# Attention probabilities turned by a DMA transpose issued from ScalarE, with two PSUM banks for O

## The diff under test

The eight PE transposes of a unit and VectorE's copy of them go. ScalarE's queue issues one DMA transpose of a unit, 128x1024 bf16 (256 KB), from SBUF to SBUF, at the place where the PE transposes stood (behind group S+4). The product with V waits for that DMA, as do the exponentials two units on, which write the same source buffer. O alternates between PSUM banks 6 and 7, the first of which held the transposes. The first transpose of the normalised activations waits for the last O to be read, in place of the last copy.

```diff
-    ps_o = pbank(7)
+    ps_o = [pbank(6), pbank(7)]
...
+    pt_ld = [nc.alloc_semaphore(f"pt{i}_ld") for i in range(2)]
...
-        def p_transpose(u):
-            e.wait_ge(sem["pn_v"], u + 1)
-            if u >= 1:
-                e.wait_ge(sem["pte_v"], u)
-            for j in range(8):
-                mm = e.transpose(ps_t[0][:, j * 128:(j + 1) * 128],
-                                 pe_s[u % 2][:, j * 128:(j + 1) * 128],
-                                 idb[:, :])
-            mm.then_inc(sem["tp_t"], 1)
-
         def attn_out(u):
             half, t, hh = u // 8, (u // 2) % 4, u % 2
-            e.wait_ge(sem["pte_v"], u + 1)
-            if u >= 1:
-                e.wait_ge(sem["oev_a"], u)
+            e.wait_ge(pt_ld[u % 2], 16 * (u // 2 + 1))
+            if u >= 2:
+                e.wait_ge(sem["oev_a"], u - 1)
...
             if k == 0:
-                e.wait_ge(sem["pte_v"], NU)
+                e.wait_ge(sem["oev_a"], NU)
...
         def unit_exp(u):
             e.wait_ge(sem["max_v"], u + 1)
             if u >= 2:
-                e.wait_ge(sem["tp_t"], u - 1)
+                e.wait_ge(pt_ld[u % 2], 16 * (u // 2))
...
+        def unit_turn(u):
+            e.wait_ge(sem["pn_v"], u + 1)
+            if u >= 2:
+                e.wait_ge(sem["o_t"], u - 1)
+            e.dma_start_transpose(
+                pt_s[u % 2][:, :].rearrange("p (h q) -> p h q", h=8),
+                pe_s[u % 2][:, :]).then_inc(pt_ld[u % 2], 16)
...
             if G in S_AT:
                 unit_exp(S_AT[G])
+            if G in T_AT:
+                unit_turn(T_AT[G])
             if G in O_AT:
                 unit_oev(O_AT[G])
...
-        def unit_pt(u):
-            e.wait_ge(sem["tp_t"], u + 1)
-            if u >= 2:
-                e.wait_ge(sem["o_t"], u - 1)
-            e.tensor_copy(pt_s[u % 2][:, :], ps_t[0]).then_inc(sem["pte_v"], 1)
```

More of the change, by code:

```diff
@@ L364, in attn_out @@
                 mm = e.matmul(
-                    ps_o[(h % 2) * 64:(h % 2) * 64 + 64,
-                         (j % 4) * 128:(j % 4) * 128 + 128],
+                    ps_o[u % 2][(h % 2) * 64:(h % 2) * 64 + 64,
+                                (j % 4) * 128:(j % 4) * 128 + 128],
                     vt_ap(half, t, hh)[:, (h % 8) * 64:(h % 8) * 64 + 64],
@@ L443, in tensor_prog @@
                 scores(S_AT[G])
-            if G in T_AT:
-                p_transpose(T_AT[G])
             if G in O_AT:
@@ L566, in unit_oev @@
                     ot[half][:, hec * TH + t * 128:hec * TH + t * 128 + 128],
-                    ps_o[:, j * 128:(j + 1) * 128], AF.Identity,
+                    ps_o[u % 2][:, j * 128:(j + 1) * 128], AF.Identity,
                     bias=bvs[:, hec:hec + 1], scale=1.0)
@@ L812, in vector_prog @@
                 unit_max(S_AT[G])
-            if G in T_AT:
-                unit_pt(T_AT[G])
             if kind == "pj" and i == 31:
```

## The computation

```python
x = layernorm(x + attn(x))          # x: (4, 2048, 4096)
x = layernorm(x + ffn(x))           # x @ W.T + b, plus a 256-wide low-rank part

def attn(inputs):
    x = conv1d(inputs, conv_w, 3 taps, 4096 -> 3072) + conv_b
    q, k, v = split(x, 3)           # blocks of 128 tokens, then 16 heads of 64
    qh, kh, vh = q @ wq + bq, k @ wk + bk, v @ wv + bv
    scores = causal(qh / 8 @ kh.T)  # 128 x 128 in each block and head
    p = softmax(scores)
    o = p @ vh
    return (o @ wo + bo) @ proj_w + proj_b
```

## The kernel as it stood

| | |
|---|---|
| median of 3 runs | 1516.86 us (1515.42 to 1518.76) |
| the profiled execution, its own time | 1515.36 us |
| its span, slowest core (core 6) | 1513.8 us |
| spans of the 8 cores | 1499.9 to 1513.8 us |
| granted TensorE clock, mean of each core | 0.994 to 0.996 |
| busy: TensorE | 1460.9 us (97%) |
| busy: VectorE | 759.5 us (50%) |
| busy: ScalarE | 277.3 us (18%) |
| busy: GpSimd | 143.1 us (9%) |
| chain that ended last, by engine | PE 84%, DMA 10%, DVE 2%, ACT 1% |

### One profiled run, no edit

The page is one execution under the profiler, slowest core; times in us unless marked ns, Lnnn a source line. Parts: engine busy times, 40 slices in busy tenths (PEclk is TensorE's granted clock), DMA queues, the critical chain, the costliest instruction groups (busy, mean ns, idle before and its releaser), DMA issues.

```text
span 1513.8 us, 20093 instructions; the slowest of 8 cores (1499.9 to 1513.8 us)
## 1 busy us (share of the span) xinstructions
PE 1460.9 (97%) x7200; PEld 667.8 (44%) x7200; DVE 759.5 (50%) x1289; ACT 277.3 (18%) x735; POOL 143.1 (9%) x255
## 2 busy tenths in 40 slices
PE   5899999999999999999999899999999999999996
PEld 2344444444444444444444444545444444444442
DVE  5777666666666676666153796752111211211144
ACT  2222000000000000000365574422000100100034
POOL 1011111111111111113000000010000000000000
PEclk9999999999999999999999999999999999999998
DMA  8886776777766767777977343882625526427359
GB/s 206 213 214 129 114 115 110 114 115 115 115 114 112 116 115 115 113 115 119 166 128 133 110 164 97 211 174 55 117 38 97 93 50 109 80 46 125 56 153 292
DMA packets 64784, 188.18 MB, mean 124 GB/s; under 512 B 6704, under 2 KB 6832, under 8 KB 64688
## 3 DMA queue, kind: packets, MB, share of 16 engines
q0 software_dynamic: 42416, 130.04, 52.4%
q1 hardware_dynamic: 22272, 56.86, 11.7%
HBM read 300.12 MB, written 16.78 MB: 209 GB/s over the span
## 4 chain that ended last, share of the span: by engine, by line
PE 84%; DMA 10%; DVE 2%; issue 1%; SPq 1%; ACT 1%; POOL 0%; ACTq 0%; DVEq 0%; POOLq 0%
PE psB L313 19%; PE psA L313 18%; PE psB L478 15%; PE psA L478 15%; PE psA L437 6%; DMA xs<-xT 4%; DMA wvb<-wv 3%; PE psA L406 2%; PE psA L417 2%; PE psA L427 2%; PE psB L458 2%; PE psB L284 2%; DMA wraw<-cw 2%; DMA bias_a<-projb 1%; SPq L951 1%
## 5 line engine op out<-in xcount | busy, mean ns | idle before, releaser
L478 PE MATMUL psA<-wfs,x1ta 128*128 128x512 bf16 x1024 | 228.2, 379 | 0.0
L478 PE MATMUL psB<-wfs,x1tb 128*128 128x512 bf16 x1024 | 226.2, 379 | 0.0
L677 DVE TENSOR_TENSOR w<-wraw 128x512 f32<-128x512 bf16 x176 | 121.4, 690 | 188.4 <-DMA wraw<-cw 186.5
L313 PE MATMUL psA<-xt,wraw 128*128 128x512 bf16 x704 | 213.0, 379 | 2.0 <-DVE wab L681 2.0
L313 PE MATMUL psB<-xt,wraw 128*128 128x512 bf16 x704 | 211.3, 379 | 0.0
L313 PE MATMUL psB<-xt,wab 128*128 128x512 bf16 x704 | 209.4, 379 | 0.0
L313 PE MATMUL psA<-xt,wab 128*128 128x512 bf16 x704 | 209.4, 379 | 0.0
L892 POOL DMA_DIRECT2D wraw<-cw x192 | 102.0, 531 | 607.3 <-PE psA L313 260.0
L478 PEld LDWEIGHTS psB<-wfs,x1tb 128*128 128x128 bf16 x1024 | 100.2, 98 | 120.9
L478 PEld LDWEIGHTS psA<-wfs,x1ta 128*128 128x128 bf16 x1024 | 99.6, 98 | 117.2
L680 DVE TENSOR_TENSOR wab<-w,wraw 128x512 bf16<-128x512 f32 x176 | 121.8, 692 | 19.3 <-DVE w L677 1.4
(11 more groups left out here) (105 smaller groups left out, 1091.2 us busy)
## 6 DMA issues: line engine op xcount, KB each, us to landing
wraw<-cw POOLq DMA_DIRECT2D x192, 384.0 KB, 5.7
wfs<-Wp POOLq DMA_DIRECT2D x32, 1024.0 KB, 8.9
xs<-xT SPq DMA_DIRECT2D x32, 513.0 KB, 19.2
xst<-xn SPq DMA_DIRECT2D x16, 1024.0 KB, 5.8
out<-stg SPq DMA_DIRECT2D x32, 512.0 KB, 6.7
pjw<-projw POOLq DMA_DIRECT2D x8, 1024.0 KB, 50.5
wqb<-wq POOLq DMA_DIRECT2D x4, 512.0 KB, 13.5
wkb<-wk POOLq DMA_DIRECT2D x2, 1024.0 KB, 28.0
```

Source lines behind the costliest of these rows:

```text
L313: mm = e.matmul(pbank((oc % 2) * 4 + comp), w, xt_ap(dc, comp), start=(dc == 0), stop=(dc == DC - 1))
L478: mm = e.matmul(pbank(half * 4 + t), x1t_tile(half, dc, t), wfs[n % NWS][:, i * 512:(i + 1) * 512], start=(dc == 0), stop=False)
L677: e.tensor_add(w02[:, :], raw[:, 0:n], raw[:, 2 * n:3 * n]).then_inc(sem["w02_v"], 1)
```

## Timing with the edit

Change in run time: +2.7%.

The changed kernel takes 1558.09 us (median), against 1517.31 us for the kernel before on the same chips: a ratio of 1.0266, with a 95% interval of 1.0246 to 1.0286. It is slower by 41 us. One of its four executions took 1831 us with four of its cores at a granted clock of 0.81; executions disturbed in this way, which turn up with every kernel here, are left out of all ratios.

A forecast was written before the change was run, and what follows sets the result against it. TensorE was taken to bound the attention, with the DMA transpose now on the path to each product; 1.7 us for each unit, 28 us in all, gave 1543 us, between 1508 and 1595 us, slower with 0.74.

The forecast's parts named there:

- The saving: Attention, TensorE the limit: removing eight transposes (0.66 us a unit) gives back at most about 10.5 us over 16 units.
- The time left: Attention: ScalarE issues the transpose 9.9 us behind the product two units earlier, leaving 4.0 us of 13.9 us.
- The bill: Attention: a transpose latency near 7.5 us costs 1.7 us for each unit, 28 us in all.
- a modest surcharge on all transposes: Attention: transposes slower than a plain load's 5.7 us and sharing engines with weight loads, so latency near 7.5 us.

## Afterwards

### Why the prediction was right in direction and wrong in its route

**Main cause, shown.** The change is slower, 1558 us against 1517, because two of the 16 DMA transposes per core share the 16 DMA engines with weight loads that the kernel runs at that time, and then take 21.1 and 29.2 us in place of 3.1. While both run the engines take one 250-byte packet of the transpose for one 3.9 KB packet of the load (168 and 168 in 4 us), and a transpose has 1,056 of them. TensorE waited 14.2 and 22.1 us for these two. With the weight loads left out, the changed kernel took 1521.4 us and the kernel before 1524.6 us: all of the 41 us went with them. With every byte still loaded, but most of these loads held back until a transpose had landed, the changed kernel took 1528.1 us: 30 of the 41 us were gone.

**The saving: TensorE is the limit, and gives back 0.66 us for each of 16 units, at most 10.5 us.** The limit is right, the size is not: a unit that met no load took 6.51 us in place of 6.96, so 0.45 us. The 0.66 us ran from the first weight load of the transposes, at 872.54 us, to the next group, and until 872.91 us the group before was still running. Sixteen units at 0.45 us would be 7 us, and even these do not all show: with neither weight nor residual loads, the stretch from the first product to the 16th was 4.3 us shorter than before. The last unit of each half keeps its 5.64 us, and in the second half TensorE's scores wait for ScalarE's exponentials.

**The time left: the transpose is issued behind the exponentials of the next unit, so 4.0 us remain for it.** This step failed. ScalarE's queue issued it at 797.85 us, amid these exponentials (four of the eight started later, and they ran until 799.5), and issuing took 1.25 us. From the two long ones, 29.2 - 22.1 and 21.1 - 14.2, a transpose has about 7 us before a product waits. The prediction had put the issue 9.9 us behind the product of two units earlier, with 0.7 us in it for ScalarE's squares that none of its rows shows; here it came 5.7 us behind (product at 792.16 us).

**The bill: a latency near 7.5 us for every unit, with half of the excess paid by each.** This is the step that carried the 1543 us, and it failed twice. The typical transpose took 3.1 us, less than the 5.7 us of a plain load of 256 KB, and no product waited for these. The bill came from two that were three and four times as long as the 7.5 us, and each paid its whole length beyond 7 us, not half. The prediction did name the shared engines and the weight loads, but as a modest surcharge on all transposes; it should have priced the meeting with one load in packets. That the time, 1558 us, came within 15 us of the forecast is luck as far as the size goes: a sum of 16 small surcharges stood near the price of two long waits.

**What the prediction left out.** After each long wait TensorE ran at a granted clock of 0.50, 1.2 of 2.4 GHz, for 5.6 to 5.7 us: the next unit took 9.2 to 9.3 us in place of 6.5, 5.5 us in all. And the residual loads in the second half of the units meet transposes too: one took 9.3 us and held its product for 3.3 us, and the granted clock was at 0.50 for some 3 us behind that wait as well. This ate the saving there (9th to 16th product: 53.6 us before, 55.7 changed, 52.9 with neither weight nor residual loads).

The Trainium skill, DMA: Bandwidth & Descriptors, Issuing engines are not separate DMA queues, says that transfers from ScalarE, SyncE or GpSimd run on the same 16 engines and interleave; the trace agrees: the two queues took turns packet by packet, 168 against 168 in 4 us.

**What stays open.** The stretch from the attention to the FFN differed between the kernels (106.0 before, 112.0 changed, on core 6; 105.1 to 112.0 over the cores of the changed kernel), and VectorE waited longer there for residual and bias loads (21.5 us against 12.8 on core 6). That this comes from their meeting the 2 MB load `atb` is not shown, and why their order shifts was not tried. Two PSUM banks for O alone were not run either.

### What to carry to other kernels

Before work is moved from a computing engine to DMA, look for what else is in flight where the new transfer runs: a transfer of many small packets beside a bulk load of large ones moves at the bulk load's packet rate, however few its bytes. Price it as its packets times the load's time for one packet, for each meeting, and not as one mean latency; here some 4 us before the first packet came on top. Holding back the bulk loads recovered 30 of 41 us, since its pieces still met the next transpose; whether pieces that land in the gap between two transposes would recover the rest was not run. And shorter load packets made each meeting shorter, but not the kernel faster.

### What the runs showed of the hardware that was not expected

- A DMA transpose of 128x1024 bf16 from SBUF to SBUF landed 3.0 to 3.1 us after its issue when nothing else ran, in 1,056 packets, and its issue kept ScalarE's queue for 1.25 us. A plain load of 256 KB in the kernel before took 5.7 us.
- Beside a load with 3.9 KB packets it took 20 to 30 us; with packets half and a quarter as long the longest took 19.3 and 14.3 us. With all three sizes the engines took one packet of the transpose for one of the load (168 and 168, 720 and 723, 418 and 418), from some 4 us after the issue on.
- ScalarE's queue issued a DMA at 797.85 us while activations ahead of it in program order were still running, until 799.5 us.
- In the waits of 14.2 and 22.1 us the granted clock fell, and it stood at 0.50 for the first 5.6 to 5.7 us of matmuls after them; behind a wait of 3.3 us it stood there for some 3 us.
